# Cross-attention scores as float32r parts, two heads in the halves of the array, one unrolled block with the query block outermost

### Which function is being tuned?

```python
x = x + L0_xattn(layernorm(x), ctx, ctx, mask, Wq, bq, Wk, bk, Wv, bv)
...
q = _heads(x_q @ Wq.T + bq)          # 16 heads, 2048 x 16
k = _heads(x_k @ Wk.T + bk)          # 16 heads, 1601 x 16
v = _heads(x_v @ Wv.T + bv)
scores = jnp.einsum('bhqw,bhkw->bhqk', q, k) / np.sqrt(W)
scores = scores - 10000.0 * (1.0 - m)
p = jax.nn.softmax(scores, axis=-1)
h = jnp.einsum('bhqk,bhkw->bhqw', p, v)
```

### What does the change do?

- Queries and keys are split into two float32r parts; three products of parts (high by high, low by high, high by low) take 48 contraction rows, 50 with the mask and 52 with the maxima.
- Even and odd heads lie in partitions 0 to 63 and 64 to 127, and consecutive products, of the scores and of the maxima, alternate between these halves.
- Projections and attention are one block. Keys are projected first; the value projections and the later query pieces stand between the maxima of step 0. The bias of the values becomes a product with a row of ones, and their copy goes to ScalarE. The split of a piece is one pass of ScalarE and one of VectorE (two and three before).
- All 16 steps are unrolled, with the query block outermost; the copies of the group's values by GpSimd are gone, and GpSimd makes the addition to x.
- The remainder of the keys is 66 columns (one taken twice), and a bank of remainders holds two query tiles of two heads of one half.

```diff
-THIRDS_K = (0, 1, 0, 2, 0, 1)
-THIRDS_Q = (0, 0, 1, 0, 2, 1)
-ROWS_PROD = W * len(THIRDS_K)
+PARTS_K = (0, 1, 0)
+PARTS_Q = (0, 0, 1)
+PAIRS = H // 2
+ROWS_PROD = W * len(PARTS_K)
 ROWS_MASKED = ROWS_PROD + 2
-ROWS_ALL = ROWS_MASKED + 3
+ROWS_ALL = ROWS_MASKED + 2
+HALF_PE = P // 2
...
-REST = S - WHOLE * BANK
+REST = S - WHOLE * BANK + S % 2
...
+CHUNKS = [chunk for qt in range(QT) for chunk in
+          [("whole", qt, pair, par, k) for pair in range(HG // 2) for k in range(WHOLE) for par in range(2)] +
+          ([("rest", REST_AFTER[qt], par) for par in range(2)] if qt in REST_AFTER else [])]
...
+        k_aug = m.sb("k_aug", [P, PAIRS, S_ROW], F32R)
+        q_aug = m.sb("q_aug", [P, RING, HG // 2, BANK], F32R)
...
+        PIECES = [("k", 0, n0) for n0 in range(0, S, BANK)] + [("q", 0, 0), ("q", 1, 0)]
+        FIRST_K = len(PIECES) - 2
+        PIECES += [("k", 1, n0) for n0 in range(0, S, BANK)]
+        EARLY = len(PIECES)
+        PIECES += [("q", mm, n0) for n0 in range(BANK, N, BANK) for mm in range(DC)]
...
+        FILLS = [("piece", j) for j in range(FIRST_K)] + turns(0) + [("piece", j) for j in range(FIRST_K, EARLY)]
+        FILLS += [fill for g in range(1, NORM_GROUPS) for fill in turns(g)]
+        BEFORE_MAX = len(FILLS)
+        late_q = [("piece", j) for j in range(EARLY, len(PIECES))]
+        late_v = [("value", t) for t in range(KT)]
...
+        def group_of(step):
+            return step % GROUPS
+
+        def block_of(step):
+            return step // GROUPS
...
+            for step in range(STEPS):
+                g, qb = group_of(step), block_of(step)
...
+                pool.wait_ge(ring_free, SUMS_ENTRY[step] + 1 + BANKS)
+                xv = x_tok[:, qb * QT:(qb + 1) * QT, g * HG * W:(g + 1) * HG * W]
+                pool.tensor_tensor(xv, xv, head_out[:, :, :, :].rearrange("p q h w -> p q (h w)"), ALU.add).then_inc(added, 1)
...
+            def max_chunk(b, step, c):
+                g, slot = group_of(step), step % RING
+                kind = CHUNKS[c][0]
+                if kind == "whole":
+                    _, qt, pair, par, k = CHUNKS[c]
+                    at = HALF_PE * par
+                    last = pe.matmul(b[:, :], q_aug[at:at + ROWS_MASKED, slot, pair, qt * P:(qt + 1) * P],
+                                     k_aug[at:at + ROWS_MASKED, HG // 2 * g + pair, k * BANK:(k + 1) * BANK],
                                      start=True, stop=True)
...
+            def score(it, t, pair):
+
+                rows = key_rows(t)
+                g, slot = group_of(it), it % RING
+                pe.wait_ge(score_free, 2 * KT * it + 2 * t + pair + 1)
+                for par in range(2):
+                    at = HALF_PE * par
+                    last = pe.matmul(scores[pair][0:rows, par, :],
+                                     k_aug[at:at + ROWS_ALL, HG // 2 * g + pair, t * P:t * P + rows],
+                                     q_aug[at:at + ROWS_ALL, slot, pair, :], start=True, stop=True)
+                last.then_inc(score_ready, 1)
...
             def weigh(it, t):
-                rows = key_rows(t)
+                rows, g, slot = key_rows(t), group_of(it), slot_of(t)
...
+                    last = pe.matmul(acc[HEAD_PE * h:HEAD_PE * (h + 1), :], values[0:rows, g, t, h, :],
                                      probs[slot][0:rows, h, :], start=(t == 0), stop=(t == KT - 1),
                                      tile_position=(0, HEAD_PE * h))
...
+            def split_piece(j):
+                which, mm, _ = PIECES[j]
+                n0, n1 = piece_cols(j)
+                n = FILLS.index(("piece", j))
+                hi, lo = (parts[j % 4][:, i, 0:n1 - n0] for i in range(2))
+                dve.wait_ge(hi_done, j + 1)
+                dve.scalar_tensor_tensor(lo, bank[n % 4][:, 0:n1 - n0], (bq if which == "q" else bk)[:, mm:mm + 1],
+                                         hi.bitcast(F32), ALU.add, ALU.subtract).then_inc(free_dve, 1)
...
+            for it in range(STEPS):
+                step(it)
```

More of the change, by code:

```diff
@@ L6 @@
 F32 = mybir.dt.float32
+F32R = mybir.dt.float32r
 BF16 = mybir.dt.bfloat16
@@ L45 @@
 WHOLE = S // BANK
-REST = S - WHOLE * BANK
+REST = S - WHOLE * BANK + S % 2
+REST_AT = S - REST
+S_ROW = S + S % 2
 RING = 4
-CHUNKS_QT = HG * WHOLE + 1
-CHUNKS = QT * CHUNKS_QT
+REST_AFTER = {qt: (qt - 1, qt) for qt in range(1, QT, 2)}
+CHUNKS = [chunk for qt in range(QT) for chunk in
+          [("whole", qt, pair, par, k) for pair in range(HG // 2) for k in range(WHOLE) for par in range(2)] +
+          ([("rest", REST_AFTER[qt], par) for par in range(2)] if qt in REST_AFTER else [])]
 BANKS = 3
 SLOT_LAST = 3
-PLACES = KT * HG
 LEAD = 18
@@ L114, in project @@
[L114 to L131, removed]
@@ L132, in project @@
-        PIECES_K = sum(piece[0] == "k" for piece in PIECES)
-        FIRST_K = PIECES_K // DC
-        n_act = FILLS_T + len(PIECES)
-        block = scope.enter_context(nc.Block())
[L140 to L185, removed]
@@ L310, in attend @@
[L310 to L320 removed]
+        mask_raw = mask_lo = mask_i[:, :].bitcast(F32)
@@ L346, in attend @@
-        out_chain = m.sem("out_chain")
-        CHAIN_MAX = 4
-        HALF = KT // 2 + 1
+        bank = [scores[i // 2][:, i % 2, :] for i in range(4)]
+        x_in = [m.sem(f"x_in{g}") for g in range(NORM_GROUPS)]
+        ctx_in = [m.sem(f"ctx_in{i}") for i in range(2)]
+        mask_in, wk_in, wq_in, wv_in = m.sem("mask_in"), m.sem("wk_in"), m.sem("wq_in"), m.sem("wv_in")
+        ident_zero, ident_made = m.sem("ident_zero"), m.sem("ident_made")
+        ones_set, values_set, mask_split = m.sem("ones_set"), m.sem("values_set"), m.sem("mask_split")
@@ new lines, in project_and_attend @@
+        bank_full, free_act, free_dve = m.sem("bank_full"), m.sem("bank_free_act"), m.sem("bank_free_dve")
+        hi_done = m.sem("hi_done")
+        parts_out = [m.sem(f"parts_out{i}") for i in range(4)]
+        rows_in = m.sem("fixed_rows_in")
+        keys_in = [m.sem(f"keys_in{g}") for g in range(GROUPS)]
+        q_in = [m.sem(f"q_in{i}") for i in range(RING)]
+        score_free, score_ready = m.sem("score_free"), m.sem("score_ready")
+        probs_free, acc_free = m.sem("probs_free"), m.sem("acc_free")
@@ new lines, in piece_cols, with turns @@
+        def piece_cols(j):
+            which, _, n0 = PIECES[j]
+            return n0, min(S if which == "k" else N, n0 + BANK)
+        def turns(g):
+            return [("turn", g, c) for c in range(DC)]
+        FILLS = [("piece", j) for j in range(FIRST_K)] + turns(0) + [("piece", j) for j in range(FIRST_K, EARLY)]
+        FILLS += [fill for g in range(1, NORM_GROUPS) for fill in turns(g)]
+        BEFORE_MAX = len(FILLS)
+        late_q = [("piece", j) for j in range(EARLY, len(PIECES))]
@@ new lines, in project_and_attend, with by_dve, freed, late_fills @@
+        late_v = [("value", t) for t in range(KT)]
+        for i in range(KT):
+            FILLS += late_v[i:i + 1] + (late_q[i // 2:i // 2 + 1] if i % 2 == 0 else [])
+        assert len(FILLS) == BEFORE_MAX + len(late_q) + len(late_v)
+        def by_dve(fill):
+            return fill[0] == "piece"
+        def freed(n):
+            return sum(not by_dve(f) for f in FILLS[:n]), sum(by_dve(f) for f in FILLS[:n])
+        def late_fills(c):
+            return [BEFORE_MAX + c // 2 - 1] if c % 2 == 1 and 1 <= c // 2 <= len(FILLS) - BEFORE_MAX else []
@@ L350, in attend, with entries_of @@
+        HALF_S = 2 * BANK
         SUMS_AT = 2 * HG + 2
         ROWS_LATER = 6
-        def is_first(it):
-            return isinstance(it, int) and it == 0
-        def is_last(it):
-            return isinstance(it, int) and it == STEPS - 1
-        def entries_of(it, ahead):
-            taken = 0 if is_first(it) else LEAD
-            plan = [(1, c) for c in range(taken, CHUNKS)] if ahead >= 1 else []
+        def entries_of(it):
+            plan = [(it + 1, c) for c in range(LEAD if it else 0, len(CHUNKS))] if it + 1 < STEPS else []
@@ L365, in entries_of @@
             complete = len(plan)
-            plan += [(2, c) for c in range(LEAD)] if ahead >= 2 else []
-            if ahead >= 1:
+            plan += [(it + 2, c) for c in range(LEAD)] if it + 2 < STEPS else []
+            if it + 1 < STEPS:
                 plan.insert(min(complete + ROWS_LATER, len(plan)), "rows")
-            if not is_first(it):
+            if it:
                 plan.insert(min(SUMS_AT, len(plan)), "sums")
             return plan
-        BEFORE_FIRST = CHUNKS + 1
@@ L389, in sums_turned, with place_of @@
-        def sums_turned(it):
-            return 1 if is_last(it) else SUMS_AT + 1
-        ENTRIES = entries_before(STEPS - 1) + len(entries_of(STEPS - 1, 0)) + 1
+            return len(CHUNKS) + 1 + sum(len(entries_of(i)) for i in range(it))
+        ENTRIES = entries_before(STEPS) + 1
+        def place_of(it, entry):
+            return entries_before(it) + entries_of(it).index(entry)
```

(201 more changed lines are left out.)

501 lines of the change are left out of this document (180 added, 321 removed).

### What does the profiler show before the change?

One profiled execution on the slowest core, in us unless ns is written; L12 is line 12 of the kernel. 1 busy time (PEld: TensorE's weight loads), 2 busy tenths in 40 slices (PEclk: granted clock), 3 DMA queues, 4 the chain that ended last, 5 costly groups with the idle time before them and its releaser, 6 DMA issues. The chain is left out here.

```text
span 1489.6 us, 21971 instructions
## 1 busy us (share of the span) xinstructions
PE 1327.3 (89%) x6519; PEld 664.6 (45%) x6520; DVE 883.8 (59%) x1788; ACT 686.7 (46%) x940; POOL 144.7 (10%) x125
## 2 busy tenths in 40 slices
PE   0678999999999999999979998989999987999646
PEld 0341233333333333332224665557777765788414
DVE  8667988888888888888336554211111126222596
ACT  0321566666666666666752000022222214444497
POOL 9000000000000000000000006200000025000200
PEclk9985999999999999999979999999999999999879
DMA  3475000000000000000044002154435426000001
GB/s 125 88 159 82 0 12 11 11 11 11 11 11 11 11 11 11 11 0 1 1 178 168 1 1 78 36 183 159 157 127 169 146 53 79 0 0 1 18 0 57
DMA packets 60617, 81.92 MB, mean 55 GB/s; under 512 B 8513, under 2 KB 46337, under 8 KB 60066
## 3 DMA queue, kind: packets, MB, share of 16 engines
q1 hardware_dynamic: 57506, 73.03, 16.5%
q0 software_dynamic: 3072, 8.39, 2.8%
HBM read 58.72 MB, written 22.38 MB: 54 GB/s over the span
## 5 line engine op out<-in xcount | busy, mean ns | idle before, releaser
L588 DVE TENSOR_REDUCE max_part<-ring 128x1 f32<-128x512 f32 x768 | 485.7, 683 | 73.3 <-PE ring L414 68.9
L553 ACT ACTIVATE probs<-scores 128x1024 f32<-128x1024 f32 (+1 forms) x416 | 408.0, 1021 | 189.7 <-PE scores L444 187.6
L414 PE MATMUL ring<-k_aug,q_aug 98*128 (+2 forms) x1024 | 316.9, 346 | 8.5 <-issue 2.7
L444 PE MATMUL scores<-q_aug,k_aug 101*128 (+2 forms) x832 | 311.0, 385 | 6.9 <-ACT probs L553 3.4
L463 PE MATMUL acc<-probs,group_values 128*32 128x512 f32 (+1 forms) x1664 | 221.2, 604 | 0.0
L444 PEld LDWEIGHTS scores<-q_aug,k_aug 101*128 (+2 forms) x832 | 80.1, 99 | 245.2 <-issue 149.6
L414 PEld LDWEIGHTS ring<-k_aug,q_aug 98*128 (+1 forms) x1024 | 90.9, 99 | 141.0 <-DVE max_part L588 47.5
L1435 DVE TENSOR_TENSOR ehidden<-esilu,egu 128x320 f32<-128x320 f32 x64 | 31.2, 487 | 205.1 <-ACT esilu L1398 205.1
L1339 PE MATMUL egu<-slot_rowsT,ew 128*128 128x320 f32 x512 | 143.3, 438 | 2.5 <-DMA ew<-in_ew 2.5
L961 PE MATMUL gu<-tokT,sw_sb 128*128 128x512 f32 x256 | 117.3, 603 | 4.4 <-DVE hidden L1053 4.3
L1339 PEld LDWEIGHTS egu<-slot_rowsT,ew 128*128 128x128 f32 x512 | 97.8, 192 | 44.6 <-issue 6.8
(11 more groups left out here) (236 smaller groups left out, 1205.7 us busy)
## 6 DMA issues: line engine op xcount, KB each, us to landing
ew<-in_ew SPq DMA_DIRECT2D x48, 512.0 KB, 4.9
q_aug<-q_parts SPq DMA_DIRECT2D x96, 64.0 KB, 2.2
slots_in<-zeros SPq DMA_DIRECT2D x4, 1280.0 KB, 14.4
k_aug<-k_parts SPq DMA_DIRECT2D x24, 200.1 KB, 10.6
slot_rows<-slots_in SPq DMA_DIRECT2D x32, 128.0 KB, 4.1
slots_out<-y_sb SPq DMA_DIRECT2D x32, 128.0 KB, 1.7
ctxT<-in_ctxT SPq DMA_DIRECT2D x2, 1601.0 KB, 10.7
q_parts<-thirds SPq DMA_DIRECT2D x8, 384.0 KB, 3.7
```

Source lines behind the costliest of these rows:

```text
L414: last = pe.matmul(bank[:, at:at + n], q_aug[0:ROWS_MASKED, bass.ds(it % RING * (HG * BANK) + h * BANK + qt * P, P)], k_flat[0:ROWS_MASKED ...
L444: last = pe.matmul(scores[pair][0:rows, j, :], k_flat[0:ROWS_ALL, bass.ds(at // QB * (HG * S) + h * S + t % KT * P, rows)], q_aug[0:ROWS_A ...
L553: act.activation(probs[slot][0:rows, 2 * pair:2 * pair + 2, :], scores[pair][0:rows, :, :], ACT.Exp, scale=SCORE_SCALE).then_inc(score_fre ...
L588: dve.tensor_reduce(max_part[:, qt, h, k:k + 1], bank[:, :], AX.X, ALU.max).then_inc(ring_free, 1)
```

### How long did it take before?

| | before |
|---|---|
| median of three runs | 1492.45 us |
| span of the profiled execution | 1489.6 us |
| PE busy | 1327.3 us (89%) |
| DVE busy | 883.8 us (59%) |
| ACT busy | 686.7 us (46%) |
| POOL busy | 144.7 us (10%) |

### What was predicted before the run?

VectorE was to bound each attention step at 34 us, 5.4 less, 81 us over 15 steps; with about 20 us ahead of step 0, 1492 - 81 - 20 = 1391, put at 1402 for imperfect overlap and slower weight loads (1365 to 1462).

### What happened to the run time?

Slower: a run takes 5.0% more time than it did.

The kernel got slower: 1565.17 us (median of four runs, 1560.45 to 1581.0) against 1492.38 us, a ratio of 1.0504 with a 95% interval of 1.0454 to 1.0554. The profiled execution spans 1564.0 us where that of before spans 1489.6 us.

A forecast was written before the change was run, and what follows sets the result against it.

The forecast's parts named there:

- the expected gain: Whole kernel: 81 us less over 15 attention steps and about 20 us less ahead of step 0.
- The halves of the array: TensorE in the attention: two heads run together, so score and maximum products take about 13 us a step, not 25.5.
- with some waiting that is 34 us a step: Attention step bound by VectorE: 30.5 us of reductions, about 2 us of other work, some waiting; 5.4 us less.
- a window of 39.6 us: Attention step before the change, TensorE busy 39.29 of 39.60 us; the saving of 5.4 us a step was counted from it.
- a lesser form of the rival: Attention: the clock falls to 1.2 GHz because TensorE idles more; no size given, slower in all 0.08.
- The main form of the rival: Attention: float32r products take twice bf16's time, halves do not overlap; 65 us a step, about 1850 us; slower in all 0.08.
- The projections: Ahead of step 0: fewer VectorE passes, keys stored during normalization, value products between the first maxima; about 20 us less.
- the last step: End of the attention: without reductions, paced by ScalarE, forecast to stay as it was.

### Why was the prediction wrong?

The prediction was 1402 us (1365 to 1462), faster with 0.90; the kernel took 1565 us against 1492 us.

The main cause of the slowdown is that TensorE's granted clock fell to 1.2 GHz in every step of the attention but the last, 200.9 us in all against about 6 us before, while the expected gain that should have outweighed anything of the kind did not come, because at full clock TensorE's program order and the ring of three banks, not the length of its products, set the pace.

**The halves of the array: right, and worth little.** It was forecast that float32r products stream about as fast as bf16 ones and that two heads run together. Both hold where halves alternate: the two products of a pair start together and pairs follow at 0.24 us. The Trainium skill ("TensorE: Matmul & The Clock Gate", The mechanism) has products in different row groups of the array run concurrently; the trace agrees. But after a product that uses all rows, or alone behind a wait, a float32r product holds TensorE for 0.34 to 0.43 us; with bf16 parts put in, 0.23 to 0.31 us.

**The term that was mis-sized: "with some waiting that is 34 us a step".** The work of VectorE was forecast at 32.5 us a step and measured at 32.5 to 32.8 us; the waiting was wrong. 1.5 us were put down for it, and it is 6.8 us at full clock: with the remainders spread out, the one step that had no fall took 39.3 us, against 38.6 us before the change. The changed kernel itself has no such step between the first and the last. The rest, up to the 43.8 us that steps 1 to 14 took, is the fall of the clock, for which the sum had nothing. The gain was also counted from a window of 39.6 us that is 1 us longer than a step before the change (38.6 us); from 38.6, steps of 34 us would have given 69 us and not 81. In each tile of 128 keys the fourth maximum bank waits for VectorE's first reduction, and the value product of 1.0 us stands behind that bank, so a tile is a chain of 2.95 us, as long as before. Two runs show the chain. With half of each reduction left out the tile took 2.67 us, with VectorE busy only 20.0 of 35.7 us; there a second chain through ScalarE's exponent is done only 0.11 us before the value product starts. With the value product issued one bank earlier and nothing else changed it took 2.71 us, a step at full clock 36.5 us, and the kernel 1479 us, 0.9907 (0.9861 to 0.9953) of the time before the change. The step of 34 us that the sum stood on was a load, not a schedule.

**The clock: named as a lesser form of the rival, without a price.** The time came out on the side of that rival, and the clock did fall; the reason that it gave for the fall is another matter. The price was measured inside one execution with the remainders spread out: the step without a fall took 39.3 us, one with 10.2 us of half clock 43.3 us, one with 23.9 us 48.4 us, so 0.38 to 0.39 us lost for each us of half clock. Steps 1 to 14 had 10.7 us of it each, which makes about 4.2 of the 5.2 us that each lost; the rest is the step at full clock, which did not get shorter. Step 0 (61.6 us against 45.4) ran at half clock for 51.0 us. By the same rate the 195 us of half clock that came in addition cost about 76 us, an estimate, where the span grew by 74.4 us. The main form of the rival, twice a bf16 product's time and no overlap, did not happen.

**What sets the falls off stays open.** The reason given, that TensorE idles more, fits some of the runs, when steps at full clock are compared. Before the change TensorE was busy 38.19 of 38.50 us in a step, and steps 1 to 14 had no fall. With half of each reduction left out it was busy 35.19 of 35.70 us and the half clock in the attention was 34.3 us; with the value product issued earlier, 35.43 of 36.50 us and 95.3 us; with the remainders spread out, 36.20 of 39.30 us and 210.5 us. But two runs do not fit. With an extra product ahead of each bank the clock fell, in the profiled execution, with TensorE busy all the time, and stayed at 1.2 GHz over 140 us of unbroken work. With bf16 parts TensorE was busy less (33.2 of 37.5 us) and the half clock shrank to 59.1 us. That kernel took 1446.47 us, so the type of the parts has a share in the loss too, through the clock and through the length of a lone product. Letting products of the same half follow each other did not hold the clock either (41.4 us a step at full clock, 60.6 us in a step that ran mostly at half). The Trainium skill (the same page, What's actually happening) says that the gate is set by how busy the engine has been recently; by the profile's busy share, the run with the extra product and the one with bf16 parts do not bear that out.

**The projections: right in direction, smaller.** About 20 us were forecast ahead of step 0, 11.9 us came (first exponent at 132.3 us in place of 144.2). The keys and queries in two parts of 32 bits go through DRAM on queues that are full at that point: the busy share of the DMA engines was 1.0 from 40 to 70 us, and ScalarE waited 16 us for a store of queries, until 55.1 us. With bf16 parts, half the bytes, the first exponent came at 115.5 us. TensorE was also said to be mostly waiting in the first maxima before the change, while the row of that stretch has it busy 30.68 of 38.00 us.

**The rest was right.** ScalarE's exponents cost the same, the last step, forecast to stay, got 2.1 us shorter, and what follows the attention hardly moved (1.3 us less).

### What carries over to other kernels?

A bound by load (the busiest engine's work in a step) is the floor of a stage, not its time: before counting on it, follow one tile in the timeline and ask which instruction stands behind which wait in each engine's fixed order, above all a long product behind a short one that needs a place in a small ring. When products get shorter, the order that was right for long ones has to be set again; here one product moved by one bank turned 5.0% slower into 0.9% faster. And read the granted clock by stage for every run, since a stage that held 2.4 GHz can lose it when its mix of products changes.

### What did the runs show of the hardware?

- Two float32r products of 50 to 52 rows and 512 columns in the two halves of the array start within 3 to 4 ns of each other and take 0.24 us for both in a dense run; one alone ahead of a product on other rows takes 0.43 us, where bf16 takes 0.31 to 0.32 us. Its weight load shows 0.18 to 0.19 us against 0.10 us for bf16.
- A product in a free half can start ahead of one that is earlier in the program and waits for its own half: with two scores of one half followed by two maximum banks of the other, the first score and the first bank started together at 542.13 us, the second score at 542.46 us.
- With a product of 128 rows ahead of each bank the granted clock fell to 1.2 GHz, in the profiled execution, and stayed there from 960 to 1100 us with TensorE busy all the time. In the changed kernel it fell in every step from 1 to 14 though, from 195 to 797 us, TensorE never stood idle for more than 0.35 us at a time.
- Three steps of the same work in one execution, with the remainders spread out, took 39.3, 43.3 and 48.4 us with 0, 10.2 and 23.9 us of half clock.
